# The first layer's running sums go two channels at a time between the messages of the next block, and the product that signals used masks shrinks from 448 columns to 16

## The chip, the core and the metric

The kernel runs on one core of one Trainium2 chip. Its time is the device time of one execution in microseconds (us), the median of three runs. The core has these engines: PE (TensorE, matrix products; PEld is its weight load), DVE (VectorE), ACT (ScalarE), POOL (GpSimd) and SP (SyncE, which here only issues transfers). Each engine runs its own list of instructions in order, and they meet at semaphores: an instruction can wait until a counter has reached a value.

## The reference

A graph has 3125 nodes with 16 channels and 100,000 edges sorted by destination. Four layers follow one another, each of the form x = x + layer(relu(layernorm(x))). The change lies in the first layer, and one line of it also acts in the second. The first layer computes, for every edge with the ends a and b,

```python
F_s = householder(mlp(a, b)); F_d = householder(mlp(b, a))   # two-layer MLP, 32 -> 64 -> 16
L_sd = -F_s.T @ F_d                                          # per edge, 16 x 16
msg_s = coef * (L_sd @ b);  msg_d = coef * (L_sd.T @ a)      # coef from the nodes' degrees
out = x - x0.at[src].add(msg_s) - x0.at[dst].add(msg_d)      # x0: zeros, one row for each node
```

The second layer also makes a message for each edge and adds it up by source; the third and fourth add up by destination.

## The kernel before

The edges lie on the 128 partitions, 800 on each (`TILES`), so that a column of 128 edges is a tile. Work goes in 50 chunks of 16 tiles; two chunks are a pair, and five pairs (160 tiles) are a block, so layer 0 has 25 pairs and five blocks. In layer 0 a chunk passes through all engines:

- POOL fetches the source rows of 13 of the 16 tiles by indirect transfers (`gat`, line 667). The other three are picked on PE by one-hot products (`pick0`, `fold0`). There are two buffers `gat`, and POOL may begin chunk c+2 only when ACT has read chunk c.
- ACT copies the rows into `packed` and `rs` (`pack`, lines 892 to 894; line 893 gives the buffer back to POOL).
- PE turns `packed` (`mlp0`, line 2012) and runs the MLP (lines 2024 and 2036), and between its parts adds the messages of two chunks before to their source nodes: four groups of eight products (`scatter_group`, line 1956), each of masks `stat_h` (the stationary side) by one-hot rows. Behind the fourth group `masks_used` (line 1962) runs a product of zeros over the whole 448 columns of the accumulator, which adds nothing and whose end signals that the masks may be overwritten.
- DVE makes the messages in 13 dependent steps (`messages0`), each behind a wait for the one before (`Chain.link`). While a step drains it issues other work for the chunk behind (`meanwhile(k)` after step k): splitting, the masks (`weigh_term`, line 1171) and the one-hot rows (`onehot_tile`, line 1153). Tile 12, after step 10, is the first of group 3 and waits until PE is done with that group of two chunks before. At the start of a chunk DVE also writes the one-hot columns from which PE picks (`columns`, line 1507).

The messages to the destination side stay in the SBUF tensor `wide` (128 partitions x 800 tiles x 16 channels). As destinations are sorted, their sums are running sums along the tiles that start anew where the destination changes (`same` is 0 there). `scan_block` makes them for one block: 16 scans of 160 tiles, one for each channel, each starting from `tail`, the sums at the end of the block before (line 1591), and then one copy of the new `tail` (line 1594). In the kernel before it stands on DVE as a whole behind the fifth pair of each block, between two pairs. After it SP writes the block to memory (`store_running`, line 516), and when all five are there POOL fetches the last sums of every node (`get_last`, line 726).

Layer 1 (the second) uses the same `scatter_group` and `masks_used`, once in each of its 50 chunks. Layers 2 and 3 do not call `masks_used`, and keep `scan_block` as it is.

Of the kernel before, what the change touches and what calls it, by code (L numbers as in the profile page):

```python
# [5 lines left out]
ALU = mybir.AluOpType  # L6
# [8 lines left out]
C = 16  # L15
# [7 lines left out]
PAIRS = CHUNKS // 2  # L23
NP = 112
# [13 lines left out]
BT = 160  # L38
BLOCKS = TILES // BT
BP = BT // (2 * CT)  # L40
# [47 lines left out]
def gnn_program(nc, x, src, dst, edge_attr, edge_weight, w1_0t, b1_0, w2_0t, b2_0,  # L88
# [17 lines left out]
    with ExitStack() as ctx:  # L106
# [12 lines left out]
        zeros = sb("zeros", [128, LO], BF16)  # L119
# [316 lines left out]
        def _(sp):  # L436
# [62 lines left out]
            def sorted_order():  # L499
# [26 lines left out]
                def load_digits(n, i, first=False):  # L526

                    for s in range(2):
                        if not first:

                            sp.wait_ge(s_masked[n], (2 * i + s) * UN[n] + (RING[n] - UN[n]))
                        at = bass.ds((i * (2 * CT) + (s * CT + CT - PT[n])) * EP, PT[n] * EP)
                        sp.dma_start(digits_of(n, s), digits_t.rearrange("d t e -> d (t e)")[:, at].unsqueeze(0)
                                     .to_broadcast((HR if n == 0 else NP, 2, PT[n] * EP))).then_inc(s_lob[n][s], 16)
# [32 lines left out]
                    load_digits(0, k)  # L567

                with sp.Fori(0, BLOCKS - 2) as o:
                    load_digits(0, o * BP + (BP + 2))  # L570
                    store_running(0, o)
                    with sp.Fori(3, BP + 2) as k:
                        load_digits(0, o * BP + BP + k)
                load_digits(0, (BLOCKS - 1) * BP + 2)
                store_running(0, BLOCKS - 2)
                with sp.Fori((BLOCKS - 1) * BP + 3, PAIRS) as i:
                    load_digits(0, i)
                store_running(0, BLOCKS - 1)
                sp.wait_ge(s_rows, 2)
                sp.dma_start(rows_of(table1), nh[:, :, :]).then_inc(s_tab, 16)  # L580
                load_digits(1, 0, first=True)
# [444 lines left out]
        def _(dve):  # L1026
            step = {}
            v = nc.vector
# [425 lines left out]
            def sorted_order():  # L1454
# [170 lines left out]
                keep_high0(0, 0)  # L1625
                keep_high0(1, 1)
                STEPS0 = 13
                F0 = BP * 2 * STEPS0 + 2
                tiles0 = {0: (0, 1), 2: (2,), 4: (3,), 6: (4,), 7: (5,), 8: (6,), 9: (7,), 10: (12,), 11: (13,), 12: (14, 15)}
                dve.sem_inc(s_ohs0, 2)  # L1630

# [11 lines left out]
                    if q == 1:  # L1643
                        last.then_inc(s_stat[0], 1)

                def chunk0(c, i, s, chunk, i_behind=None, more=True):
# [12 lines left out]
                    def meanwhile(k):  # L1659
                        if behind:  # L1660
                            if k == 1:
                                split_message(chunk - 1)
                            if k in (3, 5):
                                weigh_term(i_behind, 1 - s, chunk - 1, (k - 3) // 2)
                        if more and k == 4:
                            keep_high0(s, chunk + 2)
                        if behind:
                            for t in tiles0.get(k, ()):
                                onehot_tile(0, chunk - 1, 1 - s, t)

                    at = bass.ds(i * (2 * CT) + s * CT, CT)
                    messages0(c, s, chunk, packed[:, s, :, 0, :], packed[:, s, :, 1, :],
                              rs[:, s, :].unsqueeze(2).to_broadcast((EP, CT, C)),
                              rd[:, at].unsqueeze(2).to_broadcast((EP, CT, C)), wide[:, at, :], meanwhile)

                def pair0(c, i, i_behind, more=True):
                    n0 = c.n
                    chunk0(c, i, 0, 2 * i, i_behind, more)
                    chunk0(c, i, 1, 2 * i + 1, i, more)
                    assert c.n - n0 == 2 * STEPS0, c.n  # L1680

                pair0(c, 0, None)
                with dve.Fori(0, BLOCKS - 1) as o:
                    with dve.Fori(0, BP) as k:
                        j = o * BP + k
                        pair0(Chain(dve, s_chain[0], o * F0 + k * (2 * STEPS0)), j + 1, j)
                    cb = Chain(dve, s_chain[0], o * F0 + BP * (2 * STEPS0))
                    scan_block(cb.link, o)
                    assert BP * 2 * STEPS0 + cb.n == F0
                with dve.Fori(0, BP - 2) as k:  # L1690
                    j = k + (BLOCKS - 1) * BP
                    pair0(Chain(dve, s_chain[0], k * (2 * STEPS0) + (BLOCKS - 1) * F0), j + 1, j)
                pair0(c, PAIRS - 1, PAIRS - 2, more=False)
                scan_block(c.link, BLOCKS - 1)
                dve.wait_ge(s_ohs0, CHUNKS)
                stage_low(PAIRS - 1, 1, (0,)).then_inc(s_low[0], 1)
# [229 lines left out]
        def _(pe):  # L1926
# [32 lines left out]

            def masks_used(n):  # L1960

                te.matmul(acc, zeros[0:1, 0:NP], zeros[0:1, :], start=False, stop=False,
                          skip_group_check=True).then_inc(s_sfree[n], 1)

            def scatter(n, chunk, s, ring, terms, masks, shared=False):
# [491 lines left out]
```

## Time and profile before

| what | us |
|---|---|
| median of three runs (3343.6 to 3351.85) | 3346.55 |
| the profiled execution | 3368.11 |
| its span, first to last instruction | 3366.1 |
| PE busy in the span | 2714.0 (81%) |
| DVE busy | 2681.0 (80%) |
| POOL busy | 2224.7 (66%) |
| ACT busy | 1334.2 (40%) |

The profiled execution is 21.6 us longer than the median of the plain runs, and 2.0 us longer than its own span. Layer 0 lies between about 200 and 1230 us of the span, its chunks between 252 and 1166 us. The granted TensorE clock has two levels, and a share of 1.00 in a stretch is the higher one, 0.50 the lower.

### The profile page before, as it was taken

What the parts mean: (1) busy time and instruction counts of PE and PEld (TensorE: products, weight loads), DVE (VectorE), ACT (ScalarE), POOL (GpSimd) and SP (SyncE); (2) the same over time, 40 slices, a digit from 0 to 9 for tenths busy, and PEclk for the clock granted to TensorE, in tenths of its full rate; (3) what the DMA queues carried; (4) which work ended last, traced back from release to release, by engine and by line L of the source; (5) the groups of instructions that cost most, each with busy time, mean ns of one, the idle gap of its engine ahead of it and who ended that gap; (6) DMA issues with size and microseconds to landing.
All of it is one profiled execution on the core that took longest, in us unless ns stands there. A gap on an engine that the chain in (4) does not pass through costs nothing.

```text
span 3366.1 us, 55513 instructions
## 1 busy us (share of the span) xinstructions
PE 2714.0 (81%) x16042; PEld 2155.4 (64%) x16042; DVE 2681.0 (80%) x5664; ACT 1334.2 (40%) x2368; POOL 2224.7 (66%) x2308
## 2 busy tenths in 40 slices
PE   5619989899898823999999997888648988889882
PEld 5507878788787713998898895555426665656561
DVE  8856988979898918999998896888725888888883
ACT  0004645556465502666666664545301212212120
POOL 0267767767777266887887873555426777777774
PEclk8657989989899956999999998999858999999996
DMA  3031111111111013211111112334302121221211
GB/s 118 9 110 19 19 31 18 32 17 18 31 19 32 21 16 115 30 30 30 27 29 30 30 22 67 119 111 118 96 3 42 37 53 31 56 53 39 51 33 25
DMA packets 152614, 150.21 MB, mean 45 GB/s; under 512 B 61663, under 2 KB 134597, under 8 KB 149372
## 3 DMA queue, kind: packets, MB, share of 16 engines
q1 hardware_dynamic: 85628, 126.25, 12.6%
q0 software_dynamic: 66944, 23.48, 7.0%
q8 instruction: 16, 0.26, 0.0%
q14 instruction: 26, 0.21, 0.0%
HBM read 119.56 MB, written 30.02 MB: 44 GB/s over the span
## 4 chain that ended last, share of the span: by engine, by line
PE 32%; DVE 22%; POOL 17%; issue 17%; DMA 6%; ACT 3%; DVEq 1%; POOLq 0%; ACTq 0%; SPq 0%
POOL gat L667 13%; PE p_ends L1956 12%; PE p_pair L2036 6%; DMA gat<-table,istage 4%; PE p_pair L2158 3%; DVE prod L1521 3%; PE p_ends L2049 2%; DVE wide L1591 2%; POOL last_rows L726 2%; DVE wide L1580 2%; DVE stat_m L1171 2%; DVE stat_m L1507 2%; PE p_pair L2024 2%; POOL starts L716 2%; PE p_e L2024 2%
## 5 line engine op out<-in xcount | busy, mean ns | idle before, releaser
L667 POOL DMA_INDIRECT gat<-table,istage x1750 | 1831.4, 1046 | 584.6 <-issue 465.5
L1956 PE MATMUL p_ends<-onehot,stat_m 128*112 128x448 bf16 x4000 | 952.1, 391 | 19.3 <-DVE onehot L1153 9.1
L1956 PEld LDWEIGHTS p_ends<-onehot,stat_m 128*112 128x112 bf16 (+1 forms) x4000 | 875.4, 305 | 73.5 <-issue 56.7
L1153 DVE TENSOR_SCALAR onehot<-iota_lo,lstage 128x448 bf16<-128x448 f16 x1000 | 338.5, 351 | 94.8 <-PE p_ends L1956 94.8
L862 ACT ACTIVATE hid<-p_pair,b1c 128x512 f32<-128x512 f32 x200 | 126.5, 684 | 503.0 <-PE p_pair L2296 503.0
L667 POOL DMA_INDIRECT gat<-table2f,istage x200 | 199.3, 996 | 151.1 <-ACT wide L985 98.0
L2036 PEld LDWEIGHTS p_pair<-w,hid 128*128 128x128 f32 x1600 | 211.4, 206 | 51.0 <-issue 49.2
L797 ACT ACTIVATE ea<-iota_lo,lstage 128x448 f16<-128x448 f16 x200 | 122.1, 658 | 294.3 <-PE p_ends L1956 229.8
L2158 PE MATMUL p_pair<-stat_m,tabs 112*112 112x512 f16 x800 | 194.8, 387 | 36.4 <-ACT stat_m L979 21.5
L2036 PE MATMUL p_pair<-w,hid 128*128 128x32 f32 x1600 | 217.7, 288 | 0.0
L2318 PE MATMUL p_pair<-w2t,hid 128*128 128x256 f32 x800 | 206.2, 403 | 10.3 <-DVEq L1853 10.1
L1507 DVE TENSOR_SCALAR stat_m<-onehot,row_lo 112x512 f16<-112x512 f16 (+1 forms) x350 | 154.4, 488 | 41.6 <-DVE wide L1864 23.4
L2049 PE MATMUL p_ends<-stat_m,tabs 112*119 112x384 f16 x400 | 85.2, 362 | 120.5 <-DVE stat_m L1507 120.0
L2318 PEld LDWEIGHTS p_pair<-w2t,hid 128*128 128x128 f32 x800 | 153.0, 199 | 43.4 <-DVEq L1853 17.6
L716 POOL DMA_INDIRECT starts<-rows,first_edge x56 | 58.6, 1047 | 175.4 <-DVEq L1478 143.8
L1521 DVE SCALAR_TENSOR_TENSOR prod<-onehot,row_high,p_pair 112x1024 f16<-112x1024 f16 x100 | 127.4, 1274 | 58.4 <-PE p_pair L2158 52.6
L1171 DVE TENSOR_TENSOR stat_m<-part_b,hmask_s 128x1792 bf16<-128x1792 bf16 x150 | 162.5, 1084 | 1.7
L726 POOL DMA_INDIRECT last_rows<-running,last_edge x84 | 79.4, 945 | 119.8 <-DMA running<-wide 95.1
L2158 PEld LDWEIGHTS p_pair<-stat_m,tabs 112*112 112x112 f16 x800 | 97.7, 132 | 93.6 <-issue 43.1
L2364 PE MATMUL p_ends<-stat_m,tabs 112*112 112x512 f16 x400 | 105.3, 410 | 54.8 <-DVE stat_m L1507 54.5
L767 ACT ACTIVATE hid<-p_pair,b1c 128x512 f32<-128x512 f32 x150 | 97.2, 682 | 129.9 <-PE p_pair L2024 129.9
L2049 PEld LDWEIGHTS p_ends<-stat_m,tabs 112*119 112x119 f16 x400 | 58.0, 149 | 134.5 <-issue 92.7
(336 smaller groups left out, 5432.6 us busy)
## 6 DMA issues: line engine op xcount, KB each, us to landing
onehot<-digits_t SPq DMA_DIRECT2D x100, 336.0 KB, 3.8
gat<-table,istage POOLq DMA_INDIRECT x1750, 2.4
running<-wide SPq DMA_DIRECT2D x15, 1280.0 KB
stat_m<-starts SPq DMA_DIRECT2D x10, 1600.0 KB, 6.4
onehot<-digits_t SPq DMA_DIRECT2D x50, 224.0 KB
stat_m<-digits_t SPq DMA_DIRECT2D x50, 178.5 KB
packed<-digits_t SPq DMA_DIRECT2D x25, 336.0 KB
stat_m<-digits_t SPq DMA_DIRECT2D x25, 336.0 KB, 4.3
```

The lines of the kernel that those rows point to most:

```text
L667: pool.indirect_dma_start(row(s, t, d), None, table, bass.IndirectOffsetOnAxis(istage[:, s, d, t:t + 1], 0)).then_inc(landed[s], 16)
L726: pool.indirect_dma_start(last_rows[:, g, :], None, running, bass.IndirectOffsetOnAxis(last_edge[:, g:g + 1], 0)).then_inc(s_last, 16)
L1153: row = v.tensor_scalar(onehot_row(4, g, 0, k), iota_lo[0:EP, :], lstage[:, s, 0, t:t + 1], None, ALU.is_equal)
L1171: return v.tensor_tensor(out2.rearrange("p (h c) t -> p h c t", h=H), part.unsqueeze(1).to_broadcast((EP, H, C, CT)), mask.unsqueeze(2).to ...
L1507: last = v.tensor_scalar(oht[n][:, s, b, :], digits_of(n, s)[0:NP, 0, :], row_lo[:, b:b + 1], None, ALU.is_equal)
L1521: v.scalar_tensor_tensor(unit_masked(n, u, s), high, row_high[:, 0:1], unit_picked(n, u, s), ALU.is_equal, ALU.mult).then_inc(s_masked[n], 1)
L1956: last = te.matmul(acc, masks[:, s, q, :, g * og + k], onehot_row(ring, g, d, k), start=False, stop=False, skip_group_check=True)
L2024: te.matmul(p_hid0[j][:, 0:4 * EP], w1_0[rows, j, :], xt[rows, :, :].rearrange("p q e -> p (q e)"), start=True, stop=True, tile_position=( ...
L2036: last = te.matmul(p_ab[s][0:EP, t * 2 * C:(t + 1) * 2 * C], hid[:, j, q * EP:(q + 1) * EP], w2_0[:, :], start=False, stop=True, skip_grou ...
L2049: last = te.matmul(p_picked0, tabs_r[:, k % B, k // B, :], oht[0][:, s, k % B, :], start=k == 0, stop=k == 2 * B - 1)
L2158: last = te.matmul(to, tabs[:, b, q, :], oht[n][:, s, b, o * EP:(o + tiles) * EP], start=begin, stop=end)
L2318: last = te.matmul(p_w[j % banks][0:EP, u * OO:(u + 1) * OO], hid[:, j // 2, at:at + EP], w2t_3[:, :, :].rearrange("k o i -> k (o i)"), st ...
```

## The change

`scan_block` no longer stands between the blocks, except behind the last one. The scans of block o are given out over the first four pairs of block o+1 that run once all of block o's messages are there: each of the eight chunks gets two channels, scanned after step 9 (`scan_channels`), and the two new values of `tail` are copied after step 11 (`keep_tail`). The fifth pair of a block gets none. The signal to SP comes at the end of the fourth of these pairs, so SP's stores stand later among its loads, and the stores of the last two blocks follow one another at the end. The DVE loop over pairs is now written out five pairs long, and the last block's four pairs are written out as well. The count of chained steps per block falls by the two of `scan_block`. The product of `masks_used` covers 16 columns of the accumulator in place of 448.

```diff
-                with sp.Fori(0, BLOCKS - 2) as o:
-                    load_digits(0, o * BP + (BP + 2))
+                with sp.Fori(0, BLOCKS - 2) as o:
+                    with sp.Fori(2, BP + 2) as k:
+                        load_digits(0, o * BP + BP + k)
                     store_running(0, o)
-                    with sp.Fori(3, BP + 2) as k:
-                        load_digits(0, o * BP + BP + k)
-                load_digits(0, (BLOCKS - 1) * BP + 2)
-                store_running(0, BLOCKS - 2)
-                with sp.Fori((BLOCKS - 1) * BP + 3, PAIRS) as i:
+                with sp.Fori((BLOCKS - 1) * BP + 2, PAIRS) as i:
                     load_digits(0, i)
-                store_running(0, BLOCKS - 1)
+                for o in range(BLOCKS - 2, BLOCKS):
+                    store_running(0, o)
...
-                F0 = BP * 2 * STEPS0 + 2
+                F0 = BP * 2 * STEPS0
...
+                def scan_channels(o, channels):
+                    at = bass.ds(o * BT, BT)
+                    for f in channels:
+                        v.tensor_tensor_scan(wide[:, at, f], same[:, at], wide[:, at, f], tail[:, f:f + 1],
+                                             ALU.mult, ALU.add)
+                def keep_tail(o, channels):
+                    v.tensor_scalar(tail[:, channels], wide[:, bass.ds(o * BT + BT - 1, 1), channels]
+                                    .rearrange("p a c -> p (a c)"), 0.0, None, ALU.add)
...
+                        if scans is not None and k == 9:
+                            scan_channels(*scans)
+                        if scans is not None and k == 11:
+                            o, channels = scans
+                            keep_tail(o, slice(channels[0], channels[-1] + 1))
                         if behind:
                             for t in tiles0.get(k, ()):
                                 onehot_tile(0, chunk - 1, 1 - s, t)
...
-                def pair0(c, i, i_behind, more=True):
+                def pair0(c, i, i_behind, more=True, o=None, part=0):
                     n0 = c.n
-                    chunk0(c, i, 0, 2 * i, i_behind, more)
-                    chunk0(c, i, 1, 2 * i + 1, i, more)
+                    scans = [(o, range(4 * part + 2 * s, 4 * part + 2 * s + 2)) if o is not None and part < C // 4 else None
+                             for s in range(2)]
+                    chunk0(c, i, 0, 2 * i, i_behind, more, scans[0])
+                    chunk0(c, i, 1, 2 * i + 1, i, more, scans[1])
+                    if part == C // 4 - 1 and o is not None:
+                        dve.sem_inc(s_blk, 1)
...
-                with dve.Fori(0, BLOCKS - 1) as o:
-                    with dve.Fori(0, BP) as k:
+                with dve.Fori(0, BP) as j:
+                    pair0(Chain(dve, s_chain[0], j * (2 * STEPS0)), j + 1, j)
+                with dve.Fori(1, BLOCKS - 1) as o:
+                    for k in range(BP):
                         j = o * BP + k
-                        pair0(Chain(dve, s_chain[0], o * F0 + k * (2 * STEPS0)), j + 1, j)
-                    cb = Chain(dve, s_chain[0], o * F0 + BP * (2 * STEPS0))
-                    scan_block(cb.link, o)
...
-                pair0(c, PAIRS - 1, PAIRS - 2, more=False)
+                pair0(c, PAIRS - 1, PAIRS - 2, more=False, o=BLOCKS - 2, part=BP - 2)
                 scan_block(c.link, BLOCKS - 1)
...
-                te.matmul(acc, zeros[0:1, 0:NP], zeros[0:1, :], start=False, stop=False,
+                te.matmul(acc[:, 0:C], zeros[0:1, 0:NP], zeros[0:1, 0:C], start=False, stop=False,
                           skip_group_check=True).then_inc(s_sfree[n], 1)
```

On DVE, between the fifth pair of a block and the next pair, the kernel before has the last of the 16 scans (the order calls a scan SCALAR_TENSOR_TENSOR `wide<-same,tail,wide`), the copy of `tail` and the first instructions of the next pair (`lstage`, then `columns`):

```order
L1591 ISA
L1591 SCALAR_TENSOR_TENSOR wide<-same,tail,wide 128x160
L1591 ISA
L1591 SCALAR_TENSOR_TENSOR wide<-same,tail,wide 128x160
L79 ISA
L1594 ISA [waits s_chain0]
L1594 TENSOR_SCALAR tail<-wide 128x16
L79 REGISTER_ALU
L1683 REGISTER_ALU [waits s_chain0]
L1683 COMPARE_AND_BRANCH
```

In the changed kernel none of this stands between pairs, and a chunk of the loop has two scans between step 9 (`m<-packed,mt`) and step 10 (`mt<-p_pair,ga`), ahead of the one-hot row that waits for PE (`s_ohfree0`), and the short copy behind step 11 (`m<-m,mt`):

```order
L1280 TENSOR_TENSOR m<-packed,mt 128x16x16
L1648 ISA
L1648 SCALAR_TENSOR_TENSOR wide<-same,tail,wide 128x160
L1648 ISA
L1648 SCALAR_TENSOR_TENSOR wide<-same,tail,wide 128x160
L1151 TENSOR_SCALAR onehot<-iota_lo,lstage 128x448
L79 REGISTER_ALU
L1281 TENSOR_TENSOR mt<-p_pair,ga 128x512 [waits s_chain0]
L1150 REGISTER_ALU
L1151 TENSOR_SCALAR onehot<-iota_lo,lstage 128x448 [waits s_ohfree0]
L79 REGISTER_ALU
L1284 TENSOR_TENSOR m<-m,mt 128x512 [waits s_chain0]
```

So the scans moved from a place at which every other engine's next pair is behind them to one ahead of an existing wait. On SP the last loads and stores of layer 0 stood like this before (the store of block 3, a loop of loads, the store of block 4):

```order
L516 DMA running<-wide 128x2560
L576 UNCONDITIONAL_BRANCH
L576 ISA
L533 ISA
L533 DMA stat_m<-digits_t 119x2x384
L531 REGISTER_ALU
L533 ISA
L533 DMA stat_m<-digits_t 119x2x384
L576 REGISTER_ALU
L576 COMPARE_AND_BRANCH
L516 DMA running<-wide 128x2560
```

and stand like this now:

```order
L533 DMA stat_m<-digits_t 119x2x384
L531 REGISTER_ALU
L533 ISA
L533 DMA stat_m<-digits_t 119x2x384
L573 REGISTER_ALU
L573 COMPARE_AND_BRANCH
L516 DMA running<-wide 128x2560 x2
```

The store of block 3 moved behind all loads, next to that of block 4.

## Rows read from the trace of the kernel before

**Rows 1.** The page: span, and busy time by engine.

```profile
span 3366.1 us, 55513 instructions
PE 2714.0 (81%) x16042; PEld 2155.4 (64%) x16042; DVE 2681.0 (80%) x5664; ACT 1334.2 (40%) x2368; POOL 2224.7 (66%) x2308
```

**Rows 2.** Timeline of DVE (start, duration, line; idle time before it and releaser).

```profile
448.50 0.45 DVE L1153 TENSOR_SCALAR onehot<-iota_lo,lstage 128x448 bf16<-128x448 f16 x1 [1.26 <-PE p_ends L1956]
465.23 0.34 DVE L1153 TENSOR_SCALAR onehot<-iota_lo,lstage 128x448 bf16<-128x448 f16 x1 [1.46 <-PE p_ends L1956]
...
467.65 7.18 DVE L1591 TENSOR_TENSOR_SCAN wide<-same,tail,wide  x16
474.99 0.17 DVE L1594 TENSOR_SCALAR tail<-wide 128x16 f32 x1 [0.16 <-DVE wide L1591]
476.16 0.17 DVE L1164 TENSOR_SCALAR lstage<-lo_s 128x16 f32 x1 [1.00 <-DVE tail L1594]
```

**Rows 3.** Timeline of PE around the same block end.

```profile
448.39 0.39 PE L1962 MATMUL p_ends<-zeros 1*112 1x448 bf16 x1
448.71 1.86 PEld L2036 LDWEIGHTS p_pair<-w,hid 128*128 128x128 f32 x16 [0.20 <-issue]
469.73 0.66 PE L2012 MATMUL p_xt<-identity,packed 128*128 128x128 f32 x4 [0.48 <-ACT packed L894]
477.60 2.81 PE L2049 MATMUL p_ends<-stat_m,tabs 112*119 112x384 f16 x8 [7.21 <-DVE stat_m L1507]
506.49 1.98 PE L2049 MATMUL p_ends<-stat_m,tabs 112*119 112x384 f16 x8
523.73 1.47 PE L2049 MATMUL p_ends<-stat_m,tabs 112*119 112x384 f16 x8
540.45 1.47 PE L2049 MATMUL p_ends<-stat_m,tabs 112*119 112x384 f16 x8
```

**Rows 4.** Stretches: busy time by engine, then granted clock, DMA share, GB/s.

```profile
480.00:490.00 10.00, 10.00 (x30) 5.67 (x29) 9.21 (x22) 2.53 (x4) 7.83 (x8) 0.50 0.21 26
...
1150.00:1160.00 10.00, 9.41 (x51) 8.73 (x50) 9.13 (x25) 6.18 (x12) 0.00 (x0) 1.00 0.01 2
```

**Rows 5.** Line 893 (ns min/median/max, first and last start), layer 0.

```profile
L893 ACT ACTIVATE rs<-gat x50: 221/233/256, 252.2 to 1138.3; 128x16 f32<-128x16 f32 x50
```

**Rows 6.** Waits of POOL, 240 to 1140 us (total, times, longest), and its instructions there.

```profile
POOL gat L667 <- ACT rs L893: 52.8, 8, 16.7
L667 POOL DMA_INDIRECT gat<-table,istage x624 | 643.3, 1031 | 233.8 <-issue 170.8 <-ACT rs L893 52.8 <-DMA gat<-table,istage 7.3
L657 POOL COPY istage<-ends 128x32 int32 x47 | 12.1, 257 | 0.1
```

**Rows 7.** Timeline of POOL: first wait, beside scans, beside a mask, the last gather.

```profile
253.28 0.94 POOL L667 DMA_INDIRECT gat<-table,istage  x1 [16.71 <-ACT rs L893]
469.29 1.01 POOL L667 DMA_INDIRECT gat<-table,istage  x1 [0.30 <-issue]
485.04 1.70 POOL L667 DMA_INDIRECT gat<-table,istage  x1 [0.30 <-issue]
1124.91 0.94 POOL L667 DMA_INDIRECT gat<-table,istage  x1 [0.30 <-issue]
```

**Rows 8.** The page's transfers (time to landing), and ACT's reading of the last chunk.

```profile
gat<-table,istage POOLq DMA_INDIRECT x1750, 2.4
1138.04 0.42 ACT L892 ACTIVATE packed<-gat 128x256 f32<-128x256 f32 x1
```

**Rows 9.** Timeline at the end of layer 0: SP's last store, POOL's first read of it.

```profile
1173.76 0.39 SPq L516 DMA_DIRECT2D running<-wide  x1
1178.52 1.95 POOL L726 DMA_INDIRECT last_rows<-running,last_edge  x1 [52.66 <-DMA running<-wide]
```

**Rows 10.** Waits in layer 1, 1400 to 2000 us (total, times, longest).

```profile
PE p_ends L1956 <- DVEq L1756: 7.0, 17, 0.5
DVE prod L1521 <- PE p_pair L2158: 0.2, 1, 0.2
```

More of the change, by code:

```diff
@@ L1644, in weigh_term, with chunk0 @@
                         last.then_inc(s_stat[0], 1)
-                def chunk0(c, i, s, chunk, i_behind=None, more=True):
+                def scan_channels(o, channels):
[6 more added lines that the diff above has]
+                                    .rearrange("p a c -> p (a c)"), 0.0, None, ALU.add)
+                def chunk0(c, i, s, chunk, i_behind=None, more=True, scans=None):
                     behind = i_behind is not None
@@ L1674, in chunk0 @@
                               rd[:, at].unsqueeze(2).to_broadcast((EP, CT, C)), wide[:, at, :], meanwhile)
-                def pair0(c, i, i_behind, more=True):
+                def pair0(c, i, i_behind, more=True, o=None, part=0):
                     n0 = c.n
-                    chunk0(c, i, 0, 2 * i, i_behind, more)
-                    chunk0(c, i, 1, 2 * i + 1, i, more)
+                    scans = [(o, range(4 * part + 2 * s, 4 * part + 2 * s + 2)) if o is not None and part < C // 4 else None
[4 more added lines that the diff above has]
+                        dve.sem_inc(s_blk, 1)
                     assert c.n - n0 == 2 * STEPS0, c.n
                 pair0(c, 0, None)
-                with dve.Fori(0, BLOCKS - 1) as o:
-                    with dve.Fori(0, BP) as k:
+                with dve.Fori(0, BP) as j:
+                    pair0(Chain(dve, s_chain[0], j * (2 * STEPS0)), j + 1, j)
+                with dve.Fori(1, BLOCKS - 1) as o:
+                    for k in range(BP):
                         j = o * BP + k
-                        pair0(Chain(dve, s_chain[0], o * F0 + k * (2 * STEPS0)), j + 1, j)
-                    cb = Chain(dve, s_chain[0], o * F0 + BP * (2 * STEPS0))
-                    scan_block(cb.link, o)
[L1689 to L1692, printed above, removed]
-                pair0(c, PAIRS - 1, PAIRS - 2, more=False)
+                        pair0(Chain(dve, s_chain[0], o * F0 + k * (2 * STEPS0)), j + 1, j, o=o - 1, part=k)
+                j0 = (BLOCKS - 1) * BP
+                for k in range(BP - 2):
+                    pair0(Chain(dve, s_chain[0], k * (2 * STEPS0) + (BLOCKS - 1) * F0), j0 + k + 1, j0 + k,
+                          o=BLOCKS - 2, part=k)
+                pair0(c, PAIRS - 1, PAIRS - 2, more=False, o=BLOCKS - 2, part=BP - 2)
                 scan_block(c.link, BLOCKS - 1)
```

## The prediction

> **What bounds the kernel now.** I read the page first [rows 1]: PE and DVE are both busy about 80% of the span and POOL 66%, so averages name no bound, and the stage the change touches has to be read by itself. Second, the timeline of DVE in layer 0 [rows 2]. In an ordinary chunk the reader sees DVE idle in one place, before tile 12, 1.26 to 1.46 us until PE frees group 3: DVE is not the bound of a chunk. PE in the same stretch [rows 3] waits only 0.48 us, for ACT's `packed`, which ACT makes as soon as PE's own products of the chunk before are out: PE sets the pace, and consecutive column products of line 2049 stand 540.45 - 523.73 = 16.72 us apart.
>
> At a block's end it looks different. The 16 scans take 7.18 us, 8.5 us with `tail` and the waits behind it (467.65 to 476.16), and PE stands 7.21 us waiting for the columns that DVE writes only after them. The next columns come 506.49 - 477.60 = 28.9 us later in place of 16.72: the granted clock has fallen to 0.50, its lower level of 1.2 GHz [rows 4]. So a block's end costs the wait and a chunk at half clock. How much in all four gives one row: ACT reads the gathered rows 50 times, from 252.2 to 1138.3 us [rows 5], and 49 intervals of 16.72 would be 819.3 us. 886.1 - 819.3 = 66.8 us are lost at block ends.
>
> Third, POOL's waits, because a faster PE asks for gathers sooner. From 240 to 1140 us POOL waits for a free buffer 52.8 us [rows 6], of which 16.71 once at the start, before block ends matter [rows 7]. Only 36.1 us of the rest are waits that can go; the remainder of the time POOL issues without rest. Its chunk is 13 x (1.031 + 0.30) us, the 0.30 being the issue time 170.8 / 574 between gathers, and 0.1 for the index copy less the shorter gap behind it: 17.4 us. **That is longer than PE's 16.72.** POOL keeps up today because it catches up while PE stands at the block ends.
>
> **The change part by part.**
>
> *The stop at block ends goes.* On PE alone that would return 66.8 us. What is late next is the gather. POOL's own work, from 253.28 to the end of the last gather at 1124.91 + 0.94 = 1125.85, is 872.6 us, less the waits of 36.1 = 836.5, which no order of scans shortens. The last chunk's rows would then be issued 36.1 us earlier, at 1088.8, and land 2.4 us later [rows 8] at 1091.2. ACT read them at 1138.04, so this end of layer 0 can move by 1138.04 - 1091.2 = 46.8 us: the 36.1 and the 10.7 us of lead that POOL still had. PE's sum is 66.8 and POOL's 46.8; the smaller counts.
>
> *The scans arrive in the chunks.* Two scans take 2 x 7.18 / 16 = 0.9 us. They stand after step 9, ahead of tile 12, where DVE waits 1.26 us or more [rows 2], and are hidden by it. The short copy of `tail`, at most 0.17 us (the row is for 16 channels), stands behind that wait; DVE's chunk grows to at most 16.72 - 1.36 + 1.07 = 16.43 us and stays below both others. Should the cover go, 32 chunks would cost 32 x 1.07 = 34 us. In the last chunk nothing is left to wait for PE, and there I count the whole 1.0 us as lost. Beside POOL a scan is not quite free: a gather beside it took 1.01 us [rows 7] against 0.94 undisturbed. Before, about 5 gathers at each of four block ends ran so; now up to two in each of 32 chunks: (64 - 20) x 0.07 = 3 us more. POOL also loses the quiet of the slow chunks at block ends, which I estimate at 1 us.
>
> *The DVE loop written out.* One jump for five pairs in place of one for each. The longest wait that the rows show at a loop's end is the 1.00 us before `lstage` [rows 2], with the chain's drain in it; with three turns of the loop this is between -20 x 1.00 and +3 x 1.00 us on DVE, which does not set the pace. I take nothing.
>
> *SP's stores.* A store now waits for the end of the pair whose loads were issued just before, and the loads behind it wait for the next pair's masks: nothing is held. The store of block 3 now goes out some 8 us before the last, which lands within 1178.52 - 1173.76 = 4.8 us [rows 9], so it is gone when that one starts. Nothing, with 4.8 us as the upper end.
>
> *The narrow product.* It starts 0.32 us before PE's next weights [rows 3]. The whole of it is the most that a call can give, nothing the least: its signal comes no later, so a loss is excluded. With 50 calls in layer 0 that is 0 to 16 us on PE, but POOL sets the pace there once the stops are gone, so it only lengthens PE's waits: 0. In layer 1, 50 calls more, again 0 to 16 us. There PE waits for DVE 7.0 us in 600 and DVE for PE 0.2 [rows 10]: the gain falls on the engine that waits. I take 0.
>
> **Sum.** 46.8 - 1.0 - 3 - 1 = 42 us. It is made in the profiled execution, 3368.11 us, which would become 3326. The median of plain runs is 21.6 us lower; taken off it, 3346.55 - 42 = 3304.6, and I say 3305.
>
> **Rivals.**
>
> *PE stays the bound.* POOL's 17.4 us include delays by DVE: a gather beside the second mask takes 1.70 us in place of 0.94 [rows 7]. Undisturbed, a chunk would be 13 x (0.94 + 0.30) + 0.1 = 16.2 us, below PE. Once gathers set DVE's phase, they might meet fewer masks. Then the 66.8 us come back and some of the narrow product's: with half of its 16, 66.8 + 8 - 1 = 74 us, 3272 us. Against it: the masks come twice in every chunk whatever the phase.
>
> *Less is there to win.* The plain runs are 21.6 us shorter than the profiled one. If that lies in shorter half-clock stretches, layer 0 was already that much shorter in them, while POOL's end stays where it is: 42 - 21.6 = 20 us, 3326. The same comes from a bad phase. POOL's lead of some 11 us [rows 8] is used up at 17.4 - 16.72 = 0.7 us a chunk in about 17 chunks, so 33 wait for gathers (an estimate); with 0.7 us more for each, 23 us are lost. Nothing on the page locates the difference, so I give this real weight.
>
> *Scans hold up POOL.* If every gather beside a scan were stopped for the scan's length, 64 x 0.45 = 29 us would come on top of POOL's work, with the 3 already counted: 42 - 26 = 16 us, 3331. The row of 1.01 us speaks against it.
>
> The Trainium skill (SBUF — State Buffer, section "Who interferes with whom") states that a DVE instruction with two SBUF inputs, as this scan has, contends with a GpSimd instruction that reads SBUF, and that the loser waits for the whole instruction. By that rule the 29 us would be paid; the trace agrees with it only for 0.07 us of a scan's 0.45, and the row decides for me.
>
> *Slower.* PE now waits once in every chunk, about 0.48 + 17.4 - 16.72 = 1.2 us, for gathers. If the granted clock took this as a reason to stay at the lower level, a chunk would take 28.9 us, 11.5 more than POOL's. From 4 such chunks in a row on the gain is gone; with ten the time is 3346.55 - 42 + 115 = 3420. Against it: from 1150 to 1160 us PE is 94% busy, as it would be, and the clock stands at 1.00 [rows 4]; and each slow chunk lets POOL gain a lead, after which PE does not wait.
>
> **How the numbers follow.** The forecast (gathers set the pace) has 0.58, PE as the bound 0.14, the smaller gain 0.19, held-up gathers 0.05, the clock 0.04. About 0.3%, 10 us, is what a measurement of this kernel can tell from no change. The first two are faster; of the smaller gains I leave 0.06 within 10 us: faster 0.90, same 0.06, slower 0.04. The forecast's own range is 3290 to 3318, from 0.4 us for each of 33 chunks either way. The range to hold 8 in 10 reaches on both sides to the next cases: 3280 to 3328.
>
> **What would show it.** Right: `rs` of ACT at even distances of about 17.4 us once POOL's lead is used up, none of 28 us or more; POOL waits for `rs` only at the start; ACT's `packed<-gat`, today without a wait, waits for the gather; a granted clock of 1.00 through layer 0; DVE's wait before tile 12 shorter by the scans and still there; the product of zeros shorter, with layer 1 as long as before. Wrong: intervals of 16.5 us to the end (PE is the bound), gathers of 1.4 us beside scans, clock below 0.9 between block ends, or a DVE that no longer waits for PE.

## The result and the profile after

The changed kernel took 3338.1 us (median of 20 runs, 3333.47 to 3342.02), the kernel before 3347.61 us beside it (20 runs, 3338.44 to 3374.09). The medians differ by 9.5 us and the means by 13.0; the recorded ratio is 0.9955 with a 95% interval of 0.994 to 0.997, that is 10 to 20 us. So the change is faster by some 0.3 to 0.6%, which is far less than the 42 us forecast: 3338.1 lies 33 us above the forecast of 3305, and outside its range of 3280 to 3328. The runs of the kernel before lie 36 us apart, those of the changed one 9.

The profiled execution took 3336.81 us. The page, to be read beside [rows 1]:

```profile
span 3334.8 us, 55379 instructions
PE 2691.4 (81%) x16042; PEld 2151.5 (65%) x16042; DVE 2674.5 (80%) x5692; ACT 1336.6 (40%) x2368; POOL 2236.7 (67%) x2308
```

From profile to profile 3366.1 - 3334.8 = 31.3 us went, three times the difference of the medians. The place is layer 0. ACT's line 893 has become 891, and where its last start was 1138.3 [rows 5] it is now (ns min/median/max, first and last start):

```profile
L891 ACT ACTIVATE rs<-gat x50: 214/232/243, 252.3 to 1104.3; 128x16 f32<-128x16 f32 x50
```

34.0 us are won there; the span gives 31.3, so 2.7 us of them are lost again behind it. What sets the end of layer 0 now is read from three lists of waits, all from 240 to 1140 us (total, times, longest). POOL's waits, beside [rows 6], where "issue" is time in which the profile shows nothing that POOL waits for:

```profile
POOL gat L665 <- issue: 163.7, 540, 0.3
POOL gat L665 <- ACT rs L891: 20.3, 10, 15.4
POOL gat L665 <- DMA gat<-table,istage: 10.4, 34, 0.3
```

ACT's:

```profile
ACT packed L890 <- DMA gat<-table,istage: 17.7, 12, 3.8
```

DVE's:

```profile
DVE onehot L1151 <- PE p_ends L1976: 66.2, 48, 4.3
DVE lstage L1162 <- issue: 6.4, 6, 2.8
```

POOL stands still once, 15.4 us at the start, and 4.9 us in nine shorter waits; before it was 52.8 us. ACT now waits for gathers, which it did not before. The ends of both lists meet: the last gather, on POOL's timeline (start, duration, idle before),

```profile
1101.57 0.94 POOL L665 DMA_INDIRECT gat<-table,istage  x1 [0.31 <-issue]
```

and on ACT's timeline the reading of the chunks at the end of the layer

```profile
1069.25 0.42 ACT L890 ACTIVATE packed<-gat 128x256 f32<-128x256 f32 x1 [1.02 <-DMA gat<-table,istage]
1086.92 0.42 ACT L890 ACTIVATE packed<-gat 128x256 f32<-128x256 f32 x1 [1.02 <-DMA gat<-table,istage]
1103.94 0.42 ACT L890 ACTIVATE packed<-gat 128x256 f32<-128x256 f32 x1 [0.37 <-DMA gat<-table,istage]
```

1101.57 and the 2.4 us of [rows 8] make 1103.97: the 10.7 us between landing and reading that the kernel before had [rows 7, 8] are used up. The chunks stand 1086.92 - 1069.25 = 17.67 us apart there. So the gathers do set the end, as forecast; the question is where the other 30 us of the forecast are.

### The profile page after: what moved, and what is told of

Its sections match the earlier page's. It is cut to its first block, busy times and chain, and to the rows that moved or that the text cites. A ratio compares the mean times of both kernels' runs of the same rounds, so it can differ in the third digit from the quotient of the medians.

```text
span 3334.8 us, 55379 instructions
## 1 busy us (share of the span) xinstructions
PE 2691.4 (81%) x16042; PEld 2151.5 (65%) x16042; DVE 2674.5 (80%) x5692; ACT 1336.6 (40%) x2368; POOL 2236.7 (67%) x2308
## 4 chain that ended last, share of the span: by engine, by line
PE 24%; DVE 23%; POOL 23%; issue 19%; DMA 7%; ACT 3%; DVEq 1%; POOLq 0%; ACTq 0%; SPq 0%
POOL gat L665 18%; PE p_ends L1976 7%; DMA gat<-table,istage 5%; DVE prod L1519 3%; PE p_pair L2056 3%; PE p_pair L2178 3%; DVE stat_m L1169 2%; POOL last_rows L724 2%; DVE wide L1578 2%; DVE wide L1589 2%; DVE stat_m L1505 2%; POOL starts L714 2%; PE p_ends L2069 1%; DVE onehot L1078 1%; DVE onehot L1151 1%
## 5 line engine op out<-in xcount | busy, mean ns | idle before, releaser
L1976 PE MATMUL p_ends<-onehot,stat_m 128*112 128x448 bf16 x4000 | 944.6, 389 | 21.6 <-DVE onehot L1151 10.2
L1151 DVE TENSOR_SCALAR onehot<-iota_lo,lstage 128x448 bf16<-128x448 f16 x1000 | 333.9, 347 | 66.5 <-PE p_ends L1976 66.2
L2056 PEld LDWEIGHTS p_pair<-w,hid 128*128 128x128 f32 x1600 | 204.1, 200 | 41.1 <-issue 40.2
L2178 PE MATMUL p_pair<-stat_m,tabs 112*112 112x512 f16 x800 | 195.1, 388 | 36.3 <-ACT stat_m L977 21.6
L2056 PE MATMUL p_pair<-w,hid 128*128 128x32 f32 x1600 | 210.6, 282 | 0.0
L2338 PE MATMUL p_ends<-w2t,hid 128*128 128x256 f32 x400 | 106.3, 388 | 36.6 <-DVEq L1873 36.5
```

Of the source, the lines that this page charges most:

```text
L1151: row = v.tensor_scalar(onehot_row(4, g, 0, k), iota_lo[0:EP, :], lstage[:, s, 0, t:t + 1], None, ALU.is_equal)
L1976: last = te.matmul(acc, masks[:, s, q, :, g * og + k], onehot_row(ring, g, d, k), start=False, stop=False, skip_group_check=True)
L2056: last = te.matmul(p_ab[s][0:EP, t * 2 * C:(t + 1) * 2 * C], hid[:, j, q * EP:(q + 1) * EP], w2_0[:, :], start=False, stop=True, skip_grou ...
L2178: last = te.matmul(to, tabs[:, b, q, :], oht[n][:, s, b, o * EP:(o + tiles) * EP], start=begin, stop=end)
L2338: last = te.matmul(p_w[j % banks][0:EP, u * OO:(u + 1) * OO], hid[:, j // 2, at:at + EP], w2t_3[:, :, :].rearrange("k o i -> k (o i)"), st ...
```

## The experiments

The theory, in its final form: POOL's 13 gathers a chunk are a floor under layer 0, at about 17.6 us a chunk on average; the change takes layer 0 down to that floor and no edit off POOL moves it further. The forecast was too high because the profiled execution of before lay some 20 us above the median of the plain runs. Each expectation names its theories by letters of its own. Rivals: the scans among the chunks, SP's stores, the jumps of DVE's loop or the narrow product eat a gain that was there.

All twelve runs in one table. "Last `rs`" is the last start of ACT's running-sum copy, from the profile of the run; the ratio is to the kernel before on the same chip.

| run | median us | ratio and interval | last `rs` us |
|---|---|---|---|
| e1 before, again | 3351.77 | 1.0003 [0.9976, 1.003] | 1118.6 |
| e2 scans moved, wide product | 3333.79 | 0.9947 [0.9929, 0.9964] | 1103.7 |
| e3 before with the narrow product | 3350.33 | 0.9999 [0.9981, 1.0017] | 1114.9 |
| e4 after without the scans in the chunks | 3333.97 | 0.9949 [0.993, 0.9968] | 1101.8 |
| e5 after, 12 gathers | 3318.3 | 0.9887 [0.9847, 0.9928] | 1075.6 |
| e6 before, 12 gathers | 3357.76 | 1.0012 [0.9981, 1.0043] | 1115.6 |
| e7 after, all stores last | 3339.14 | 0.9942 [0.9921, 0.9963] | 1107.6 |
| e8 after, again | 3335.8 | 0.9939 [0.9914, 0.9964] | 1104.2 |
| e9 as e2, again | 3338.33 | 0.9962 [0.9941, 0.9982] | 1101.6 |
| e10 narrow product in layer 0 alone | 3334.49 | 0.9944 [0.9921, 0.9966] | 1102.8 |
| e11 after, 12 gathers, loop written out | 3295.66 | 0.9824 [0.9792, 0.9855] | 1067.1 |
| e12 after, loop written out | 3338.4 | 0.9962 [0.9942, 0.9982] | 1101.2 |

The last column is the study in short: every version with the scans moved and 13 gathers ends layer 0 at 1101 to 1108, whatever else is taken out of it; the two with the scans moved and 12 gathers end it 26 to 41 us earlier.

### How long is the kernel before (e1)

The kernel before, unaltered.

> The kernel before, unchanged, profiled once more. Theory A (the first profile of it was a long execution: its half-clock stretches after block ends were longer than usual, and I took a saving from it that the plain runs don't have): the profiled time comes near 3347, the 49 intervals of ACT's rs sum to about 866 us in place of 886, the four block ends cost about 46 us in all in place of 67, and POOL's waits for a free buffer after the first one shrink from 36 us to about 20. Rival B (plain runs are shorter somewhere else): the sum stays near 886 with block ends of 16 to 20 us each, and the difference lies in another layer.

Its profiled execution has a span of 3342.1 us, 24 less than the one the forecast was made from. The row that answers to [rows 5]:

```profile
L893 ACT ACTIVATE rs<-gat x50: 220/233/246, 251.7 to 1118.6; 128x16 f32<-128x16 f32 x50
```

Layer 0 is 19.7 us shorter with the same instructions. The timeline of PE at the first block end shows where:

```profile
481.56 2.81 PE L2049 MATMUL p_ends<-stat_m,tabs 112*119 112x384 f16 x8 [7.20 <-DVE stat_m L1507]
502.55 1.47 PE L2049 MATMUL p_ends<-stat_m,tabs 112*119 112x384 f16 x8
519.26 1.47 PE L2049 MATMUL p_ends<-stat_m,tabs 112*119 112x384 f16 x8
```

and the stretches there (busy time by engine, granted clock, DMA share, GB/s):

```profile
480.00:490.00 10.00, 8.44 (x24) 4.85 (x26) 9.75 (x26) 1.27 (x2) 7.61 (x8) 0.50 0.42 143
490.00:500.00 10.00, 10.00 (x61) 8.40 (x60) 5.62 (x19) 6.33 (x12) 6.62 (x8) 0.95 0.17 22
```

The wait is the same 7.2 us as in [rows 3], but the columns after it follow after 20.99 us and not 28.9: the clock is back at 0.95 in the second stretch, where the first profile still has the lower level, 0.50:

```profile
490.00:500.00 10.00, 10.00 (x36) 8.27 (x34) 1.33 (x4) 4.90 (x9) 4.50 (x6) 0.50 0.07 6
```

The four intervals of `rs` at block ends are 28.35, 27.65, 27.44 and 27.00 us, 11 us each above the 16.72; in the first profile they were 35.31 (and 18.20 behind it), 35.31 (and 18.44), 33.15 and 27.23. The same stops stand in the profiles of e3 and e6 below, where these intervals are 26.99 to 28.37 us, but for one of 34.69. So of 16 block ends in four profiles four are long, and three of those lie in the execution from which the forecast was made. What a stop of 7.2 us costs is thus not fixed: the half-clock stretch behind it has another length in another execution. Why one comes back sooner isn't settled here. One limit of this comparison: the profiled execution of e1, 3344.03 us, was the shortest of its ten runs (median 3351.77).

POOL's waits shrink with it, and these are what can be won:

```profile
POOL gat L667 <- ACT rs L893: 26.9, 7, 11.4
```

26.9 less the one of 11.43 at the start leaves 15.5 us, where the forecast had 36.1.

### The floor: one gather fewer (e5, e6)

In both kernels the last of the 13 tiles is fetched for the first two chunks, once into each buffer, and then left out of layer 0's chunks, so that its messages are made from old rows; the waits count one gather fewer. The core of the edit, the same in both:

```diff
-                        for t in those:
+                        for t in those[:-1] if few and at_next is not None and pairs_read is not None or few and at_next is None else those:
...
-                    act.wait_ge(s_gat[0][s], (i + 1) * ((CT - PT[0]) * 16))
+                    act.wait_ge(s_gat[0][s], (i + 1) * ((CT - PT[0] - 1) * 16) + 16)
```

> The changed kernel with 12 gathers in each chunk of layer 0 in place of 13 (the rows of one tile are fetched in the first two chunks only and then kept, so its messages are made from old rows). Theory A (in the changed kernel gathers set the pace, 17.6 us a chunk where PE could do 16.54): with 1.33 us less POOL's chunk falls to some 16.2 us, PE sets the pace at 16.54 us to the end, no wait of ACT's packed for a gather, ACT's last rs near 1070 us in place of 1104: 3303 plus or minus 6. Rival E (something else holds chunks at 17.6 us, DVE or the stores): 3330 to 3338.

> The same 12 gathers in the kernel before (rows of one tile kept as above). Theory A (there PE sets the pace, and POOL catches up at the block ends): no gain, 3343 to 3350, intervals of rs 16.72 us as before, and POOL waits some 65 us longer in all. Rival F (gathers already hold the kernel before somewhere): 3335 or less.

Taking 1/13 of POOL's work away does nothing to the kernel before (1.0012); POOL only waits longer. The 26.9 us of e1 became:

```profile
POOL gat L667 <- ACT rs L898: 59.9, 6, 11.8
```

That is 33 us more and not the some 65 expected; the gathers that are left take longer, 1061 ns on average in place of 1031. In the changed kernel the same edit gives 0.9887, and layer 0 ends 28.7 us earlier:

```profile
L896 ACT ACTIVATE rs<-gat x50: 223/232/246, 251.3 to 1075.6; 128x16 f32<-128x16 f32 x50
```

The intervals of `rs` are 16.54 us from the fifth on, with three exceptions at two places (27.95 + 16.83 and 18.59 us, taken up with e11), and `packed` has no wait for a gather. The median of 3318.3 lies above the 3303 plus or minus 6 that were expected; the profiled execution, 3305.02, is in that range. So POOL was no bound before the change and is the bound behind it. This pair carries the theory.

### What might have held up POOL or PE (e4, e7, e2, e3)

e4 leaves out the 64 scans in the chunks (the running sums of four blocks are not made):

```diff
                         if scans is not None and k == 9:
-                            scan_channels(*scans)
+                            pass
```

> The changed kernel without the 64 scans in the chunks (the running sums of the first four blocks are left out; the copies of tail and the stores stay). Theory A (gathers set the pace; a scan beside a gather costs little): 0 to 5 us shorter, 3333 to 3338, POOL's 48 chunks 0 to 4 us shorter than the 847 us that they take in the changed kernel. Rival D (the scans hold up POOL or DVE): 15 us or more shorter, 3323 or less.

It came to 0.9949 against 0.9955 of the changed kernel, and the last `rs` 2.5 us earlier. The gathers from 240 to 1140 us as a group (count, busy, mean ns, idle before):

```profile
L665 POOL DMA_INDIRECT gat<-table,istage x624 | 647.1, 1037 | 203.2 <-issue 165.8 <-ACT rs L891 22.1 <-DMA gat<-table,istage 9.4
```

and in the changed kernel:

```profile
L665 POOL DMA_INDIRECT gat<-table,istage x624 | 649.1, 1040 | 200.8 <-issue 163.7 <-ACT rs L891 20.3 <-DMA gat<-table,istage 10.4
```

So the scans cost POOL about 2.0 us in all. That is near the spread between executions: a gather takes 1038 to 1042 ns on average in the seven profiles with the scans in the chunks and 13 gathers, and 1037 here, so 0.6 to 3 us is as much as can be said. Chunks that wait for gathers stand 17.6 us apart with the scans and without.

e7 puts all five stores of layer 0 behind SP's last load:

```diff
-                    store_running(0, o)
...
-                for o in range(BLOCKS - 2, BLOCKS):
+                for o in range(BLOCKS):
```

> The changed kernel with all five stores of layer 0 behind SP's last load, so that none of them runs among the gathers of chunks 20 to 45. Theory A (the late gathers beside a store cost PE a wait of some 4 us and a stretch at half clock, but POOL goes on meanwhile, so the pace comes back): the intervals of 20 us or more go, ACT's last rs stays at 1100 to 1104, the time at 3334 to 3340. Rival G (the stores' collisions are what the gain was lost to): last rs near 1085, 3320 or less.

The five stores then issue from 1056.13 us on:

```profile
1056.13 89.61 SPq L516 DMA_DIRECT2D running<-wide  x5
```

With no store earlier, nothing is won: 0.9942, last `rs` at 1107.6. ACT still waits for gathers, longer in all and more often than the 12 times (17.7 us) of the changed kernel:

```profile
ACT packed L889 <- DMA gat<-table,istage: 24.6, 21, 3.8
```

The chunks of 20 to 21 us moved with the stores: in the changed kernel two pairs of them (20.48 and 20.70, 20.43 and 20.48 us) stand behind the stores of 605.85 and 784.09 us, in e7 one pair (20.44 and 20.88) behind 1056.13 and none before. Behind the changed kernel's third store, of 962.08, no chunk took longer than 17.86, so not every store has this effect. So the stores decide in which chunk a late gather shows, not how much later the last one is.

e2 is the changed kernel with the product over all 448 columns again, e3 the kernel before with the product over 16:

```diff
-                te.matmul(acc[:, 0:C], zeros[0:1, 0:NP], zeros[0:1, 0:C], start=False, stop=False,
+                te.matmul(acc, zeros[0:1, 0:NP], zeros[0:1, :], start=False, stop=False,
```

> The changed kernel with the wide product of zeros kept: only the scans are moved. Theory A (gathers set the pace once the stops are gone): the narrow product gives nothing, 3338 plus or minus 3, as the whole change. Rival C (the narrow product is the gain, the moved scans give nothing): 3347, as before.

> The kernel before with the narrow product alone; the scans stay between the blocks. Theory A: in layer 0 PE sets the pace between block ends, so 46 chunks of 0.18 us less, 8 us, could come back, but POOL, whose chunk is longer, then waits less at the block ends: 3339 to 3345. Rival C (it is the whole gain): 3338. If it is 3347 the product lies off the path everywhere.

The whole gain is that of the scans: 0.9947 without the narrow product, 0.9999 with it alone. In e3 the chunks stand 16.54 us apart in place of 16.72, so the product is worth 0.18 us a chunk where PE sets the pace; the last `rs` is 3.7 us earlier than in e1, and the time shows none of it (3339 to 3345 was expected).

### Does the narrow product cost layer 1 something (e8, e9, e10)

The first profiles hinted at 2 us lost in layer 1. e8 is the changed kernel again, e9 is e2 again, and e10 has the narrow product in layer 0 alone:

```diff
-                te.matmul(acc[:, 0:C], zeros[0:1, 0:NP], zeros[0:1, 0:C], start=False, stop=False,
+                te.matmul(acc[:, 0:C if n == 0 else LO], zeros[0:1, 0:NP], zeros[0:1, 0:C if n == 0 else LO], start=False, stop=False,
```

> The changed kernel unaltered, as the partner of the next two on the same chip. Expected: 3332 to 3339 us, 0.994 to 0.997 of the kernel before.

> The changed kernel with the wide product of zeros (64 columns, as before) in both layers. Theory N: the narrow product costs layer 1 about 2 us, as the earlier profiles hint (from the first row store of layer 0 to the layer's last store 825.4 us on average with the narrow one, 823.0 with the wide). Then this kernel is 2 to 4 us below the changed kernel of the same call. Theory 0: the product is hidden in both layers, the hint was spread between executions, and the two differ by under 1.5 us.

> The changed kernel with the narrow product in layer 0 alone and the wide one in layer 1. Theory N: it takes layer 1 as the wide one does and layer 0 as the changed kernel does, so it stands 2 to 4 us below the changed kernel. Theory 0: within 1.5 us of it.

(The wide product has 448 columns, not the 64 named in the second of these.) e9 came out 2.5 us above e8, not the 2 to 4 below it that a cost in layer 1 asks for, and e10 1.3 us below. The runs of e9 alone lie 16 us apart, so the hint need be no more than spread between executions: no version of the product stands out from the changed kernel.

### The jumps of DVE's loop (e11, e12)

In e5 the long chunks follow two idle times on DVE, at 633.38 and 810.60 us, both at the head of the written-out block, where the loop over blocks 1 to 3 jumps back. The timeline of DVE in e5:

```profile
633.38 0.17 DVE L1167 TENSOR_SCALAR lstage<-lo_s 128x16 f32 x1 [2.79 <-issue]
810.60 0.18 DVE L1167 TENSOR_SCALAR lstage<-lo_s 128x16 f32 x1 [2.87 <-issue]
```

e11 is e5 with the three blocks one behind another, e12 the whole changed kernel with the same edit:

```diff
-                with dve.Fori(1, BLOCKS - 1) as o:
+                for o in range(1, BLOCKS - 1):
```

> The changed kernel with 12 gathers a chunk instead of 16 (part of the messages left out, as in the earlier run with 12) and with VectorE's three middle blocks of layer 0 written out one behind another instead of as a loop over them. Theory J (the two long intervals of the run with 12 gathers, 27.95 + 16.83 at chunk 23 and 18.59 at chunk 33, come from VectorE's jump back to the head of the loop): every interval is 16.5 to 16.8 us, the idle times of 2.8 us ahead of the first one-hot of a block are gone, and the last running sum is at 1062 to 1064 instead of 1075.6 us; the time is 10 to 13 us below that run's 3318. Rival (the program's own length is what stalls the queue that brings instructions, loop or not): idle times of 1 to 3 us at other places of VectorE, and the last running sum stays at 1070 to 1080.

> The changed kernel, whole, with VectorE's three middle blocks of layer 0 written out one behind another instead of as a loop over them. With 12 gathers a chunk the same edit took 22.7 us (3318.3 to 3295.66). Theory F (with 13 gathers POOL's list of gathers sets the length of layer 0, and what the jumps back cost is won back from POOL's lead): the jumps' idle times go, but the last running sum stays at 1098 to 1106 us and the time within 5 us of the changed kernel's 3334 to 3340. Rival J (the jumps cost the same in both): the last running sum at 1090 or earlier, the time 3310 to 3325.

(The 16 gathers named in the first of these are a slip: the kernel has 13.) In e11 the idle times are gone, as DVE's waits from 240 to 1140 us show:

```profile
DVE lstage L1167 <- issue: 0.6, 2, 0.3
```

and every interval from the fifth on is 16.5 us:

```profile
L896 ACT ACTIVATE rs<-gat x50: 218/233/246, 252.3 to 1067.1; 128x16 f32<-128x16 f32 x50
```

The last `rs` is at 1067.1 and not at the 1062 to 1064 expected, since two chunks at the very start took 19.06 and 19.08 us there, as in the profile of the changed kernel and not in e5's. The median fell by 22.7 us (10 to 13 were expected), the profile's span by 6.1; the plain runs of e5 reached from 3305.02 to 3322.65, and its profiled one was the shortest of them.

In e12 the same edit gives nothing that can be measured (3338.4, 0.9962), and layer 0 ends where the floor has it:

```profile
L891 ACT ACTIVATE rs<-gat x50: 214/230/246, 252.0 to 1101.2; 128x16 f32<-128x16 f32 x50
```

So what costs 6 us (profile) to 23 us (medians) under one bound costs nothing that can be measured under another. This holds though the chunk behind a jump can be as long as one behind an old block end: behind the first jump it took 29.21 us in e4 and 28.07 in e7, whose last `rs` is still at 1101.8 and 1107.6. ACT's waits for gathers in e12 are longer than in the changed kernel (24.6 us in 17 waits against 17.7 in 12): what the jumps no longer take, the gathers do.

## Why the prediction was wrong

**The step that failed is the last one of the sum**: "The median of plain runs is 21.6 us lower; taken off it, 3346.55 - 42 = 3304.6". The 42 us were lost time of an execution that had lost more than others at its block ends: the intervals there, as given under e1, lie 67.3 us above 16.72 each, and those of e1 43.6. A plain run cannot give back what it never lost. By the same working on the rows of e1: removable waits of POOL 15.5 us; lead at the end 1118.25 - (1104.99 + 2.4) = 10.9 us, from these two rows of its timelines of POOL and ACT:

```profile
1104.99 0.94 POOL L667 DMA_INDIRECT gat<-table,istage  x1 [0.30 <-issue]
...
1118.25 0.42 ACT L892 ACTIVATE packed<-gat 128x256 f32<-128x256 f32 x1
```

26.4 - 5 = 21.4 us, or 3325. That is the first form of the rival "less is there to win" (3326), which had 0.19; the prediction said that nothing on the page located the 21.6 us. The block ends were the place to look, as the clock stood at its lower level behind them [rows 4]; what was missing was a second execution to see it in. The measured 3338.1 is 13 us above even that; about 8 of them are a second miss, in the size of the floor.

**The size of the floor.** From profile to profile the terms can be set against what they became. (1) Of the 36.1 us of waits, 4.9 stayed (20.3 - 15.4), 2.8 of them in two waits of the first chunks, where there is no block end; seven of 0.30 us are the issue time of [rows 6] under another name. (2) POOL's own work was to grow by 4 us over 836.5. It went from 253.39 to 1101.57 + 0.94, 849.1 us, less 4.9: 844.2, which is 7.7 more. The gathers grew by 649.1 - 643.3 = 5.8 us, of which e4 gives the scans 2.0. (3) The 10.7 us of lead went to the end. 36.1 - 4.9 + 10.7 - 7.7 = 34.2 us; measured between the last readings of `packed`, 1138.04 - 1103.94 = 34.1. So 46.8 - 4 was too much by 8.7 us. On e1's rows the same two misses leave 14 us, and 1118.25 - 1103.94 = 14.3 is what the profiles show; the medians of the changed kernel and of e8 gave 9.5 and 15.0. The spans of these two profiles differ by only 3342.1 - 3334.8 = 7.3 us, so the layers behind took 7 us longer in the changed kernel's execution. Why is not shown; e8 to e10 found no cost of the narrow product there.

**What bounds the kernel after** was right: POOL, once the stops are gone (e5 and e6). The rival that PE stays the bound (3272) fell with it. The 17.4 us a chunk were somewhat short: 17.6 to 17.7 us where chunks wait for gathers. (The forecast's own range has a slip that changes nothing: 33 x 0.4 us either way of 3305 is 3292 to 3318, not 3290.)

**"rs at even distances of about 17.4 us, a granted clock of 1.00"** was wrong in its picture. In the changed kernel chunks run at 16.54 us until POOL's lead is used up, then at 17.6, and now and then one or two take 20 to 21 us. One such place, on the timelines of SP, ACT and PE:

```profile
784.09 0.38 SPq L516 DMA_DIRECT2D running<-wide  x1
```

```profile
788.97 0.42 ACT L890 ACTIVATE packed<-gat 128x256 f32<-128x256 f32 x1 [3.75 <-DMA gat<-table,istage]
```

```profile
783.52 2.00 PE L1976 MATMUL p_ends<-onehot,stat_m 128*112 128x448 bf16 x8
789.86 1.12 PE L2032 MATMUL p_xt<-identity,packed 128*128 128x128 f32 x4 [4.35 <-ACT packed L892]
795.48 3.31 PE L1976 MATMUL p_ends<-onehot,stat_m 128*112 128x448 bf16 x8
```

and the stretches around it:

```profile
780.00:790.00 10.00, 5.65 (x34) 5.16 (x34) 9.53 (x25) 5.58 (x13) 7.78 (x8) 0.92 0.40 139
790.00:800.00 10.00, 10.00 (x32) 5.71 (x33) 5.14 (x16) 1.98 (x4) 7.79 (x9) 0.57 0.16 26
```

SP's store is under way, the gather lands late, PE waits 4.35 us and goes on at the lower clock: eight products take 3.31 us in place of 2.00. The prediction had "nothing is held" for the stores, and that step missed; e7 shows that it cost nothing in the sum. POOL is busy 7.78 and 7.79 us of the two stretches: it works on while PE is slow, and its lead of a few us lets the next chunks run at 16.54 again. This is the answer to the rival "slower": the clock did fall, after longer waits than the 1.2 us expected in every chunk, and what it took was made up again out of the lead that POOL gained meanwhile, as the argument against that rival had it.

**"The DVE loop written out: I take nothing"** was wrong on DVE and right in the sum. The bound of 1.00 us a turn was from a loop of short body [rows 2]; the jump back of the long one left DVE idle for 2.76 us, here on DVE's timeline (the second, at 827.75 us, took 2.77),

```profile
649.88 0.38 DVE L1162 TENSOR_SCALAR lstage<-lo_s 128x16 f32 x1 [2.76 <-issue]
```

and PE, on its own timeline, waiting behind it, with the same fall of the clock (0.66 from 650 to 660 us):

```profile
651.15 2.18 PE L2069 MATMUL p_ends<-stat_m,tabs 112*119 112x384 f16 x8 [1.44 <-DVE stat_m L1505]
```

e11 shows what it is worth where POOL is not the bound, e12 that it is worth nothing here.

**The scans in the chunks** were hidden, as worked out. On DVE's timeline two of them take 0.98 us, and tile 12 still waits for PE behind them:

```profile
762.88 0.98 DVE L1648 TENSOR_TENSOR_SCAN wide<-same,tail,wide  x2
...
765.14 0.43 DVE L1151 TENSOR_SCALAR onehot<-iota_lo,lstage 128x448 bf16<-128x448 f16 x1 [0.45 <-PE p_ends L1976]
```

Over the whole layer DVE's waits before tile 12 are 66.2 us, and in e4, without the scans, they are

```profile
DVE onehot L1151 <- PE p_ends L1976: 97.1, 50, 9.6
```

That is 30.9 us more, about the 32 x 0.98 = 31.4 us of the scans (the one wait of 9.6 us, in the chunk of 29.21, blurs it). The 3 us counted for gathers beside them came out at about 2 in e4. So the rival with 3331 us goes. By the rule of the Trainium skill (SBUF — State Buffer, section "Who interferes with whom") each scan would hold up a gather for its whole length, an estimated 29 us in all; e4 does not agree and puts it at about a tenth of that.

**The narrow product** gave nothing, as taken. On PE's timeline the next product now starts 0.14 us after it, against 0.32 in [rows 3]:

```profile
765.03 0.21 PE L1982 MATMUL p_ends<-zeros 1*112 1x16 bf16 x1
765.17 1.97 PE L2056 MATMUL p_pair<-w,hid 128*128 128x32 f32 x16
```

0.18 us a chunk is what e3's intervals show, and none of it reaches the end, neither in layer 0 (e2 against the changed kernel) nor in layer 1 (e9, e10).

**The tail** of 1.0 us for the last chunk: from the last reading of `packed` to the store `table<-nh` it was 1228.82 - 1138.04 = 90.8 us and is 1195.55 - 1103.94 = 91.6.

What stays open: why the half-clock stretch after a block end is 8 us longer in one execution than in another, why plain runs of e5 lie up to 18 us above its profiled one (those of e11, without the jumps, lie within 6 us of one another, but no long run of e5 was profiled), and why the layers behind layer 0 took 7 us longer in one profile than in the other.

## What to carry to other kernels

Work out a gain in time lost from a profile that stands where the plain runs stand; if it is 20 us above them, first find which stretch makes the difference: here it was the one that the change removes. A floor (here POOL's list, its waits taken out) carried over from one execution to another; time lost above the floor didn't, so forecast the new end and not the old end less a loss. To see whether an engine is the floor, take a little of its work away in both kernels: nothing in one and a clear gain in the other, until the next bound is met, tells more than any share of busy time.

## What the runs showed of the hardware

Two things were not expected. The jump back to the head of a long written-out loop left DVE idle for 2.76 to 2.87 us with no wait that the profile shows, with the queue that brings instructions at 49 packets and 0.40 MB on the page of the changed kernel,

```profile
q14 instruction: 49, 0.40, 0.0%
```

against 26 and 0.21 on that of the kernel before:

```profile
q14 instruction: 26, 0.21, 0.0%
```

Without the jump (e11, e12) these idle times are gone, and the queue moves 0.32 MB on their pages, less than with it, though more of the program is written out. What DVE does in the idle time the profile does not show.

And the cost of a stop on PE is not the stop: after the same wait of 7.2 us the chunk took 11 us more in one execution and over 18 in another. Nor did the length of the wait just before alone tell whether the clock fell. Waits of 4.35 and 1.44 us were each followed by a stretch at the lower clock; waits of 1.6 us, once in a chunk near the end of layer 0 in the same execution, were not:

```profile
1070.15 0.66 PE L2032 MATMUL p_xt<-identity,packed 128*128 128x128 f32 x4 [1.61 <-ACT packed L892]
```

```profile
1070.00:1080.00 10.00, 9.85 (x57) 7.67 (x58) 10.00 (x25) 4.17 (x8) 7.87 (x9) 1.00 0.07 7
```
